# A two-layer graph network: VectorE's next early one-hot ahead of the update's pre-activation, and the last sums by target every second step

## Chip, cores and metric

One core of a Trainium2 chip. The metric is the device time of one execution in microseconds, as the median of several runs. Engines are named as in the profile: PE is TensorE (PEld its weight loads), DVE VectorE, ACT ScalarE, POOL GpSimd, SP SyncE.

## What is computed

Two layers on a graph of 6250 nodes with 128 features and 106,250 edges, sorted by their target. The first layer sums gated messages of the sources at each target, runs a GRU update, and normalizes over the nodes; the second sums the edges' own features by target and by source, projects them, and normalizes each node.

```
att = sigmoid(xs @ W_att[:d] + xd @ W_att[d:] + b_att)
messages = (xs @ W_msg + b_msg) * att
aggregated = segment_sum(messages, dst)
r = sigmoid(i_r + h_r); z = sigmoid(i_z + h_z); n = tanh(i_n + r * h_n)
h_new = (1.0 - z) * n + z * x
x = layernorm(x + gamma * (h_new - mean) * rsqrt(var + BN_EPS) + beta)
new_nodes = x @ W_node.T + segment_sum(edge_attr, dst) @ W_incoming.T \
          + segment_sum(edge_attr, src) @ W_outgoing.T + glob_proj + bias
x = layernorm(x + new_nodes)
```

Here xs and xd are x at the source and the target of an edge; i_ and h_ are the thirds of aggregated @ W_ih.T + b_ih and of x @ W_hh.T + b_hh.

## The kernel before

Each engine has its program written out by hand and they meet on semaphores; the order on an engine is the order of the code.

Sums are matrix products with one-hot matrices that VectorE makes by comparing numbers. The edges go in 104 chunks of 1024 (NC). For each chunk SP loads the edge features into one of five slots (load_next, L429), which waits until the slot's scatter is over and until the sum of the chunk five before it is done. GpSimd then scatters the rows by source into a buffer in DRAM with eight indirect DMAs (L550). TensorE sums the chunk by target (sum_in, L1374; eight matmuls of line 1323), from a one-hot made by find_in (L1025), and VectorE adds the result to acc_in (add_in, L1038). There is one bank for it, so the sum of chunk c waits for the addition of chunk c - 1.

The long first part goes over 45 panels of nodes in 315 units and computes the messages' sums. Chunks 4 to 90 are summed in it at fixed units (the table sums_at). The chunks that don't fit, 91 to 103, are "late": the table sums_late gives each a step of the update, 25 (GS) meaning behind the last step.

By source the sum is made from the scattered rows, once they are in DRAM. The "early" part of it (chunks under 60) runs in 48 pieces of half a block pair, e = 0 to 47. Pieces 0 to 25 stand beside the last panels. Pieces 26 to 47 stand in the update, one in each of the steps t = 0 to 21. A piece e consists of
- load_early (L605), a 528 KB load that ScalarE issues (L613) when the sum of piece e - 2 is done, into one of two slots;
- find_early (L1032), VectorE's one-hot for it (L1036, 1024 columns), in a single buffer, so it waits for the sum of piece e - 1 beside its load;
- sum_early (L1395), TensorE's eight matmuls (L1404); ahead of an even piece a matmul with zeros opens the bank (L1393), and waits for ScalarE's copy of the pair before (keep_early, L619).

The update is the GRU in 25 steps of 250 nodes. In step t:
- TensorE makes the gates (gru_gates, L1455; lines 1461 to 1464), then the early sum of piece 26 + t, then the sums of the late chunks of t.
- ScalarE issues load_early for piece 28 + t, copies a finished pair, makes the reset and update gates of step t + 1 (L674, L675), stores the pair, and makes the tanh of step t (L679).
- VectorE makes the pre-activation (gru_pre, L1085 and L1087, one step ahead), the early one-hot of the next piece, and then the mix of step t and its statistics (gru_mix, L1092 to L1099). The one-hots and additions of late chunks (late_sums, L1101) stand ahead of the pre-activation.

The gates of step t wait for the pre-activation of step t - 2, whose banks they take; ScalarE's gates of step t wait for the mix of step t - 2.

Behind the update ScalarE loads acc_out, the early part of the sum by source, back from DRAM (L697, 3136 KB). When all sums are added, VectorE and TensorE count what the fast path left out, and only then general_done (L1188) lets SP issue the loads for the last part (L485, "back loads", about 1 MB each). In it the rest of the sum by source and the projections run.

A profile counts a float32 matmul twice, so eight matmuls of a sum show as x16.

## Time and profile before

| | us |
|---|---|
| median of 3 runs | 2001.51 |
| lowest and highest run | 1987.06, 2014.68 |
| the profiled execution | 2006.53 |
| its span, first to last instruction | 2004.7 |

Times in the rows are microseconds from the start of the span, durations marked ns nanoseconds. Busy time counts an engine's instructions. "Idle before" is the time an engine stood before an instruction, followed by what ended it; "issue" is time in which nothing that the profile shows was waited for. PEclk is TensorE's granted clock: 1.00 is 2.4 GHz, 0.50 is 1.2 GHz, and a value between is a mean over time at the two levels. The chain of work that ended last is followed back from the last instruction; each row has start, duration and what ran.

### The profile page before, as it was taken

How to read it: one execution, taken by the hardware profiler on the slowest of the kernel's cores; microseconds unless marked ns; L12 is line 12 of the kernel's file. 1: busy time of each engine (PE TensorE's matmuls, PEld its weight loads, DVE VectorE, ACT ScalarE, POOL GpSimd, SP SyncE). 2: the span in 40 equal slices, each digit the busy share in tenths (PEclk: the TensorE clock that was granted, in tenths of full speed). 3: DMA queues.
4: the chain of work that ended last, by engine and by line, in shares of the span. 5: the costliest groups of instructions: out<-in, count | busy, mean ns of one | idle time of the engine just before them, and what ended most of it. 6: DMA issues, size and time to landing. Idle time of an engine off the chain costs nothing.

```text
span 2004.7 us, 28788 instructions
## 1 busy us (share of the span) xinstructions
PE 1499.7 (75%) x10377; PEld 1363.8 (68%) x10377; DVE 1241.1 (62%) x2305; ACT 771.5 (38%) x2442; POOL 924.7 (46%) x964
## 2 busy tenths in 40 slices
PE   4364657767877888777778688887888776677997
PEld 3253546766767777676777678886877666666997
DVE  8173535655757767566568567775766244445887
ACT  0061424535545555354555445554542011110122
POOL 3637264445556556655455654554555432230000
PEclk9556768877888988687889889887988888878999
DMA  5183233333344434222222234332433633336674
GB/s 148 43 207 103 67 83 98 100 100 100 109 106 134 126 108 112 63 75 74 74 78 84 83 97 129 95 118 91 120 116 102 215 103 112 113 113 231 214 233 126
DMA packets 259077, 230.61 MB, mean 115 GB/s; under 512 B 21596, under 2 KB 227042, under 8 KB 258290
## 3 DMA queue, kind: packets, MB, share of 16 engines
q1 hardware_dynamic: 188356, 125.50, 21.9%
q0 software_dynamic: 27264, 57.60, 8.9%
q10 hardware_dynamic: 43310, 45.61, 8.3%
q8 instruction: 85, 1.39, 0.3%
q14 instruction: 62, 0.51, 0.1%
HBM read 136.32 MB, written 92.30 MB: 114 GB/s over the span
## 4 chain that ended last, share of the span: by engine, by line
PE 54%; issue 15%; DVE 14%; ACT 7%; another core or an unknown queue 7%; DMA 1%; DVEq 0%; ACTq 0%
PE ps L1427 24%; PE ps L1323 8%; ACT panels L581 7%; PE ps L1515 5%; PE ps L1416 5%; PE ps L1404 5%; DVE hots_all L1009 3%; DVE panels L1022 2%; DVE hot_all L1036 1%; DMA ea_all<-by_src 1%; PE ps L1461 1%; PE ps L1462 1%; DVE place L886 1%; PE ps L1366 1%
## 5 line engine op out<-in xcount | busy, mean ns | idle before, releaser
L550 POOL DMA_INDIRECT by_src<-ea_all,scatter_all x832 | 870.6, 1046 | 851.1 <-DMA ea_all<-in_edge_attr 488.4
L581 ACT ACTIVATE panels<-b_ring,table_all 128x140 f32<-128x140 f32 x2205 | 685.5, 398 | 713.1 <-remote 431.0
L1427 PE MATMUL ps<-panels,table_all 128*128 128x140 f32 x4410 | 693.7, 311 | 159.4 <-issue 138.8
L1427 PEld LDWEIGHTS ps<-panels,table_all 128*128 128x128 f32 x4410 | 636.5, 214 | 192.3 <-issue 189.4
L1022 DVE TENSOR_TENSOR panels<-panels,ps 128x980 f32<-128x980 f32 x315 | 366.5, 1168 | 367.5 <-remote 207.1
L1009 DVE TENSOR_TENSOR hots_all<-tab_all 128x984 bf16<-128x984 bf16 (+1 forms) x632 | 302.2, 537 | 0.0
L1323 PE MATMUL ps<-hot_all,ea_all 128*128 128x72 f32 x1664 | 247.6, 303 | 63.4 <-issue 52.1
L1323 PEld LDWEIGHTS ps<-hot_all,ea_all 128*128 128x128 f32 x1664 | 237.5, 221 | 74.0 <-issue 73.0
L1416 PE MATMUL ps<-hots_all 128*128 128x245 bf16 x1260 | 209.2, 288 | 84.1 <-issue 53.9
L1416 PEld LDWEIGHTS ps<-hots_all 128*128 128x128 bf16 x1260 | 126.1, 104 | 124.3 <-issue 107.2
L1404 PE MATMUL ps<-hot_all,ea_all 128*128 128x128 f32 x768 | 117.5, 309 | 65.7 <-DVE hot_all L1036 43.8
L1404 PEld LDWEIGHTS ps<-hot_all,ea_all 128*128 128x128 f32 x768 | 107.0, 218 | 75.3 <-DVE hot_all L1036 49.0
L1085 DVE SCALAR_TENSOR_TENSOR hots_all<-ps,b_hh_sb,hots_all 128x250 f32<-128x250 f32 x25 | 11.9, 477 | 124.1 <-ACT hots_all L674 103.5
L876 DVE TENSOR_TENSOR ranks_all<-onehot,ps 128x1568 f32<-128x1568 bf16 x26 | 46.4, 1784 | 57.8 <-remote 38.8
L1036 DVE TENSOR_TENSOR hot_all<-ps,ea_all 128x1024 f32<-128x1024 f32 x48 | 58.5, 1218 | 38.0 <-remote 26.5
L1028 DVE TENSOR_TENSOR hot_all<-ps,rel 128x576 f32<-128x576 f32 x104 | 77.6, 747 | 0.2 <-issue 0.2
L1515 PE MATMUL ps<-hot_all,ea_all 128*128 128x128 f32 x544 | 66.9, 282 | 3.4 <-DVE hot_all L1199 3.2
L1515 PEld LDWEIGHTS ps<-hot_all,ea_all 128*128 128x128 f32 x544 | 64.1, 197 | 5.9 <-DVE hot_all L1199 5.6
L1515 PE MATMUL ps<-ranks_all,ea_all 128*128 128x128 f32 x546 | 65.2, 277 | 3.4 <-DVE ranks_all L1199 3.2
L1515 PEld LDWEIGHTS ps<-ranks_all,ea_all 128*128 128x128 f32 x546 | 62.4, 192 | 5.8 <-DVE ranks_all L1199 5.8
L674 ACT ACTIVATE hots_all<-ps,b_gate 128x250 f32<-128x250 f32 x25 | 11.7, 470 | 122.8 <-PE ps L1464 107.5
L1366 PE MATMUL ps<-w_msg_sb,panels 128*128 128x132 f32 (+1 forms) x98 | 21.1, 389 | 36.1 <-DVE table_all L950 26.3
(210 smaller groups left out, 1029.1 us busy)
## 6 DMA issues: line engine op xcount, KB each, us to landing
ea_all<-in_edge_attr SPq DMA_DIRECT2D x104, 512.0 KB
ea_all<-by_src ACTq DMA_DIRECT2D x48, 528.0 KB
ea_all<-by_src SPq DMA_DIRECT2D x24, 1056.0 KB, 5.0
by_src<-zero SPq DMA_DIRECT2D x42, 528.0 KB
by_src<-ea_all,scatter_all POOLq DMA_INDIRECT x832
ea_all<-by_src SPq DMA_DIRECT2D x12, 792.0 KB, 4.8
messages<-table_all SPq DMA_DIRECT2D x1, 3168.0 KB
b_ring<-b_dram ACTq DMA_DIRECT2D x45, 70.0 KB
```

The source lines that it names most:

```text
L550: pool.indirect_dma_start(by_src if c >= LATE_CHUNK else by_src[0:BASE + REST], bass.IndirectOffsetOnAxis(ap=scatter_all[:, c, j:j + 1], a ...
L581: last = nc.scalar.activation(panel[u % 2][:, h], b_ring[:, u % B_RING], ACT.Sigmoid, bias=table[:, h, P:P + 1])
L876: v.tensor_tensor(ranks.rearrange("p (k j) b -> p k j b", j=TPC), by_chunks, rank_bank.unsqueeze(2).to_broadcast([P, SLOTS, TPC, NB]), ALU ...
L1009: last = v.tensor_tensor(o[:, w:w + UNIT].rearrange("p w (q t) -> p w q t", t=2), no.rearrange("p (q t) -> p q t", t=2).unsqueeze(1).to_br ...
L1022: v.tensor_tensor(o, o, c_bank[n % 2].rearrange("p w (h d) -> p w h d", d=WT), ALU.mult).then_inc(weighted, 1)
L1028: v.tensor_tensor(in_hot[:, c % 2], numbers[:, 0:SPAN].unsqueeze(1).to_broadcast([P, TPC, SPAN]), rel[:, c].unsqueeze(2).to_broadcast([P, ...
L1036: v.tensor_tensor(early_hot, every(numbers), tiles(early_rows[:, e % 2, :, P]), ALU.is_equal).then_inc(early_hot_made, 1)
L1323: last = mm(bank, values[:, j, 0:P], weights[:, j, :], start=(j == 0), stop=(j == n - 1))
L1404: last = mm(early_bank[:, w * P:(w + 1) * P], early_rows[:, s, j, 0:P], early_hot[:, j], start=False, stop=(k >= PAIRS_BESIDE and s == 1 a ...
L1416: last = mm(c_bank[n % 2][:, w], lo_hot[k % 2][:, at], q_hot[k % 2][:, at, 0:HQ], start=True, stop=True)
L1427: last = mm(agg_bank, table[:, h, 0:P], panel[uu % 2][:, h], start=(h == 0 and uu + 1 < EARLY_PANEL), stop=(h == NB - 1))
L1515: last = mm(out_bank[g % 2][:, w * P:(w + 1) * P], back_rows[:, i % BACK_SLOTS, j, 0:P], back_hot[i % 2][:, j], start=False, stop=(i == un ...
```

## The change

Two edits. In VectorE's loop over the steps, find_early for the next piece moves from behind gru_pre of step t + 1 to the head of the turn, ahead of late_sums and gru_pre. And in the table of late chunks the step is two times the number of late chunks before it, instead of three. Before, the 13 chunks have the steps 0, 3, 6, ..., 24 and then four times 25; now 0, 2, 4, ..., 24.

```diff
@@ -374,7 +374,7 @@
             if n < NUNITS:
                 sums_at.setdefault(n, []).append(c)
             else:
-                sums_late.setdefault(min(GS, sum(map(len, sums_late.values())) * 3), []).append(c)
+                sums_late.setdefault(min(GS, sum(map(len, sums_late.values())) * 2), []).append(c)
@@ -1110,11 +1110,11 @@
             find_early(2 * PAIRS_BESIDE)
             gru_pre(0, first_gru)
             for t in range(GS):
+                if 2 * PAIRS_BESIDE + t + 1 < 2 * PAIRS:
+                    find_early(2 * PAIRS_BESIDE + t + 1)
                 if t + 1 < GS:
                     late_sums(t + 1)
                     gru_pre(t + 1, first_gru)
-                if 2 * PAIRS_BESIDE + t + 1 < 2 * PAIRS:
-                    find_early(2 * PAIRS_BESIDE + t + 1)
                 gru_mix(t, first_gru)
```

VectorE's order, from the pre-activation of step 0 to that of step 2, before (L1036 is the early one-hot; L1092 to L1099 are the mix):

```order
L1087 TENSOR_TENSOR hots_all<-hots_all,ps 128x250
L1085 SCALAR_TENSOR_TENSOR hots_all<-ps,b_hh_sb,hots_all 128x250
L1087 TENSOR_TENSOR hots_all<-hots_all,ps 128x250
L1036 TENSOR_TENSOR hot_all<-ps,ea_all 128x1024
L1092 TENSOR_TENSOR hots_all<-panels,hots_all 128x250
L1095 TENSOR_TENSOR hots_all<-hots_all 128x250
L1097 TENSOR_TENSOR panels<-hots_all 128x250
L1099 BN_STATS stats<-panels 128x6
L1085 SCALAR_TENSOR_TENSOR hots_all<-ps,b_hh_sb,hots_all 128x250
```

The same place now (L1028 is the one-hot of a late chunk):

```order
L1087 TENSOR_TENSOR hots_all<-hots_all,ps 128x250
L1036 TENSOR_TENSOR hot_all<-ps,ea_all 128x1024
L1085 SCALAR_TENSOR_TENSOR hots_all<-ps,b_hh_sb,hots_all 128x250
L1087 TENSOR_TENSOR hots_all<-hots_all,ps 128x250
L1092 TENSOR_TENSOR hots_all<-panels,hots_all 128x250
L1095 TENSOR_TENSOR hots_all<-hots_all 128x250
L1097 TENSOR_TENSOR panels<-hots_all 128x250
L1099 BN_STATS stats<-panels 128x6
L1036 TENSOR_TENSOR hot_all<-ps,ea_all 128x1024
L1028 TENSOR_TENSOR hot_all<-ps,rel 128x576
```

The early one-hot has moved ahead of the pair L1085 and L1087 and of the late chunk's one-hot.

TensorE's order at the end of the update, the gates of the last step and what follows them, before (L1323 is the sum of a late chunk, eight matmuls each; L1485 begins the count):

```order
L1461 MATMUL ps<-panels,w_ih_sb 128x250
L1462 MATMUL ps<-panels,w_hh_sb 128x250
L1463 MATMUL ps<-panels,w_ih_sb 128x250
L1464 MATMUL ps<-panels,w_hh_sb 128x250
L1323 MATMUL ps<-hot_all,ea_all 128x72 x40
L1485 MATMUL ps<-ones,n_left 1x1 x2
```

and now:

```order
L1461 MATMUL ps<-panels,w_ih_sb 128x250
L1462 MATMUL ps<-panels,w_hh_sb 128x250
L1463 MATMUL ps<-panels,w_ih_sb 128x250
L1464 MATMUL ps<-panels,w_hh_sb 128x250
L1323 MATMUL ps<-hot_all,ea_all 128x72 x8
L1485 MATMUL ps<-ones,n_left 1x1 x2
```

Five chunks' sums stood behind the last gates, one stands there now; the other four are in the steps before.

## Rows read from the trace of the kernel before

**Rows 1.** The page, part 1: busy time, share of the span and instructions of each engine.
```profile
PE 1499.7 (75%) x10377; PEld 1363.8 (68%) x10377; DVE 1241.1 (62%) x2305; ACT 771.5 (38%) x2442; POOL 924.7 (46%) x964
```

**Rows 2.** Busy time by stretch: us; PE, PEld, DVE, ACT, POOL (instructions); PEclk, DMA share, GB/s.
```profile
1589.40:1771.65 182.25, 128.46 (x713) 113.63 (x712) 81.61 (x161) 29.47 (x73) 56.74 (x60) 0.90 0.36 108
1771.65:1804.40 32.75, 26.00 (x133) 24.09 (x131) 13.56 (x35) 4.55 (x11) 8.19 (x8) 0.70 0.37 135
1787.50:1804.00 16.50, 14.62 (x64) 13.95 (x64) 2.98 (x8) 0.00 (x0) 1.94 (x2) 0.50 0.38 154
1819.00:1990.00 171.00, 163.52 (x1398) 156.67 (x1397) 135.62 (x325) 29.25 (x71) 0.00 (x0) 1.00 0.66 213
```

**Rows 3.** Groups of instructions from 1589.4 to 1771.65: busy, mean ns | idle before, releasers.
```profile
L550 POOL DMA_INDIRECT by_src<-ea_all,scatter_all x56 | 55.7, 994 | 119.2 <-DMA ea_all<-in_edge_attr 104.3 <-issue 14.9
L1404 PE MATMUL ps<-hot_all,ea_all 128*128 128x128 f32 x337 | 55.2, 330 | 53.8 <-DVE hot_all L1036 43.8 <-issue 10.0
...
L1036 DVE TENSOR_TENSOR hot_all<-ps,ea_all 128x1024 f32<-128x1024 f32 x21 | 25.6, 1218 | 0.0
```

**Rows 4.** The chain of work that ended last, the update: start us, us, what.
```profile
1587.43 1.98 PE ps L1404 x16
...
1605.28 2.05 PE ps L1404 x16
1607.33 0.42 PE ps L1461 x2
...
1609.44 0.44 PE ps L1464 x2
1609.90 0.48 ACT hots_all L674
...
1611.25 1.23 DVE hot_all L1036
1612.52 2.05 PE ps L1404 x16
1614.57 1.74 PE ps L1323 x16
...
1621.55 3.44 PE ps L1404 x16
...
1769.60 2.05 PE ps L1404 x16
```

**Rows 5.** Timeline of VectorE, one mix (its first and its last instruction).
```profile
1612.38 0.41 DVE L1092 TENSOR_TENSOR hots_all<-panels,hots_all 128x250 f32<-128x250 f32 x1
...
1613.73 0.42 DVE L1099 BATCH_NORM_STATS2 stats<-panels 128x6 f32<-128x250 f32 x1
```

**Rows 6.** Line 1393 in the update: duration ns min/median/max, first and last start.
```profile
L1393 PE MATMUL ps<-zero x10: 277/278/278, 1602.6 to 1759.6; 1*128 1x256 bf16 x10
```

**Rows 7.** The same chain, the end of the update.
```profile
1786.48 0.32 DVE stats L1099
...
1787.85 3.67 PE ps L1323 x16
...
1800.36 3.67 PE ps L1323 x16
...
1807.23 5.40 DMA ea_all<-by_src
```

**Rows 8.** Timeline around three loads, and the issue row of the last (us to landing).
```profile
1599.52 0.38 ACTq L613 DMA_DIRECT2D ea_all<-by_src  x1
...
1773.47 0.54 SPq L427 DMA_DIRECT2D ea_all<-in_edge_attr  x1
...
1778.37 1.16 POOL L550 DMA_INDIRECT by_src<-ea_all,scatter_all  x1 [15.22 <-DMA ea_all<-in_edge_attr]
...
1783.62 0.33 ACTq L697 DMA_DIRECT2D table_all<-early_dram  x1
...
table_all<-early_dram ACTq DMA_DIRECT2D x1, 3136.0 KB, 10.9
```

## The prediction

> **What bounds the kernel now.** I read the busy line first, then the stretches, then the groups of the stretch around the change, then its chain of waits. TensorE is the busiest engine with 75% of a 2004.7 us span and VectorE follows with 62% [rows 1]; neither number says what the change is worth, since it touches only the update steps and the few sums behind them. Two stretches matter. From the end of the first early sum of the update (1587.43 + 1.98 = 1589.41) to the end of the last (1769.60 + 2.05 = 1771.65) pass 182.25 us for 21 steps [rows 2, 4]. From there to the last addition of a chunk, at 1804.4, pass 32.75 us [rows 2].
>
> In the first stretch TensorE stands still for 53.8 us before 21 of the early sums, and mostly the releaser is the early one-hot (L1036) [rows 3]. The chain shows why. Gates end at 1609.44 + 0.44 = 1609.88; ScalarE makes the reset gate, VectorE the pre-activation, and only then, at 1611.25, the one-hot; the early sum starts at 1612.52 [rows 4]. That is a hand-over of 2.64 us, 1.37 us of it ahead of the one-hot. But the one-hot needs only its rows and the end of the early sum before it (its buffer is single), which was at 1607.33. All of it could lie under the gates. VectorE's one-hot never waits for its rows: 21 of them, no idle time before any [rows 3].
>
> A step without a chunk's sum takes 1612.52 - 1605.28 = 7.24 us, one with it 1621.55 - 1612.52 = 9.03 [rows 4], both at a granted clock of 1.00, the 2.4 GHz level. 21 steps with 7 sums (t = 0, 3, ..., 18) would be 21 x 7.24 + 7 x 1.79 = 164.6 us; the other 17.7 us go with a granted clock of 0.90 [rows 2].
>
> **Edit one, the one-hot ahead.** No instruction is added or removed. find_early(e+1) stands before late_sums and gru_pre of the same turn. Gates take 1607.33 to 1609.88, 2.55 us, and the one-hot 1.27 us with its hand-over [rows 4]; where a chunk's one-hot follows it, that one has 576 columns for 1024, by an estimate from the 1.23 us some 0.7 us, and its small addition; together still under 2.55, so the cover holds. What is late next is VectorE's own round. From the end of gates: 1.37 us until the pre-activation is done, 1.77 us of mix (1612.38 to 1613.73 + 0.42 [rows 5]), 1.27 us of one-hot, together 4.4 us. TensorE needs in that time an early sum (2.05) and the next gates (2.55), 4.6 us, and 1.79 us more where a chunk is summed. So TensorE remains the bound, by 0.2 us in a plain step and 2 us in one with a sum. The opening matmul (L1393) takes 0.28 us [rows 6] once a pair, until now inside the wait; it becomes exposed.
>
> The new wait for rows is the price that the trace doesn't show. VectorE may now stand in find_early before gru_pre, and behind it stand late_sums, gru_pre and gru_mix, for which ScalarE and the gates two steps later wait. A load is issued at the end of sum e, and its one-hot must be ready when sum e+2 starts. With a pair of steps of 11.25 us (below) the rows may land 11.25 - 2.05 - 1.27 - 0.05 = 7.9 us after the issue. Bound from above: in the trace a load issued at 1599.52 was used at 1611.25 without a wait, so at most 11.7 us. From below: nothing, and the nearest row of the other kind is a 512 KB edge load, issued at 1773.47 and scattered from at 1778.37, 4.9 us, where the early load is 528 KB [rows 8]. I take 4.9, hence no cost. ScalarE's issue of the load still follows the same early sum.
>
> **Edit two, every second step.** The 13 late chunks (91 to 103) now sit at t = 0, 2, ..., 24 and none behind the loop; before nine sat inside and four behind. In the first stretch the sums become 11 (t = 0 to 20), four more. The stretch at full clock: 21 x (7.24 - 2.65) + 11 x 1.79 + 11 x 0.28 = 96.4 + 19.7 + 3.1 = 119.2 us. A pair is 2 x 4.59 + 1.79 + 0.28 = 11.25 us. The clock is a choice. It was 0.90 with idle time in every step, 1.00 over 171 us in which TensorE was 96% busy, but 0.50 in the stretch of the last sums, which was 89% busy [rows 2]. With the idle time gone I take 0.96: 119.2 / 0.96 = 124.2 us. **Gain: 182.25 - 124.2 = 58.0 us** (63 at a clock of 1.00, 50 at 0.90).
>
> Of this clock the Trainium skill says in "TensorE: Matmul & The Clock Gate", "HAM oscillation — how this bites in real kernels", that idle gaps between groups of matmuls drop it to the lower level and that steady work keeps it up. By it the stretch would be 119.2 us and the time 5 us under mine; the 0.50 of a stretch that was 89% busy is why I don't take it whole.
>
> The end: the last step's statistics end at 1786.48 + 0.32 = 1786.80, and only then four sums run alone, one each 4.17 us from 1787.85 to 1804.03, at the 1.2 GHz level [rows 2, 7]. Now the last one (t = 24) follows the last gates. TensorE's path from the last early sum is three gates and two sums, 3 x 2.55 + 2 x 1.79 = 11.2 us, under VectorE's 1786.80 - 1771.65 = 15.15; add 0.35 us for the last addition. So 15.5 us instead of 32.7: **gain 17.2 us** (between 15 and 17.7).
>
> Something comes back. The 3136 KB load of acc_out is issued by ScalarE at 1783.62, as long after the last early sum as it will be then (12.0 us), and lands after 10.9 us [rows 8], at +22.9. Today the first back load goes out at 1807.23 [rows 7], +35.6; then it goes at 35.6 - 17.2 = +18.4, so they share the engines for 4.5 us. **Cost: 3 us** (0 to 4.5).
>
> POOL needs 8 x (0.99 + 0.27) = 10.1 us a chunk (55.7 us busy and 14.9 idle at issue over 56 [rows 3]), less than a pair. Chunk c is loaded after sum c - 5, so after the first sum of the update chunks 96 to 103 are left: 81 us of scatters beside a stretch of 124. No cost.
>
> Sum: the profiled execution's own 2006.5 us (span 2004.7 and 1.8 around it) - 58.0 - 17.2 + 3 = 1934.3. Its time lies 5.0 us over the median of the runs, 2001.5, so I give 1930 for the median.
>
> **The rivals.**
> *The clock stays at 0.90.* For it: the lower level while 89% busy. Against: the upper one at 96%. The stretch is 132.4 us, 8 more: 1938.
> *VectorE's round takes over.* Its margin in a plain step is 0.2 us, and ScalarE's load issue and copies stand in the same round. If it is 0.9 us too long in each of the 10 plain steps: 7 to 9 us more, 1938.
> *The rows come late.* The same traffic in two thirds of the time raises a DMA share of 0.36 [rows 2] to some 0.5. A pair bound by them is the landing + 1.23 + 2.05 + 0.1. At 9.8 us, midway from 7.9 to 11.7, 10.5 pairs of 13.2 us make 138.6 us, 14 more: 1944. At 11.7, 34 more: 1964.
> *The order changes nothing.* The one-hot waits for something that ends with the gates, the hand-over stays; then four more sums in the loop cost 7 us and the end gives 17: 1994. Against it: its only waits are for its rows and the early sum.
> *Slower.* VectorE, stuck before the pre-activation, makes the loop a round trip of load, one-hot and sum: from a landing of 15.3 us a pair takes 18.7 us and all is lost, at 19.1 us it is 2% slower, 2042. The place would be the wait ahead of L1036. The 11.7 us of the trace speaks against it, at a lower DMA share.
>
> A page rule bears on the scatters. Row first: a DMA_INDIRECT has a mean of 994 ns over 56 [rows 3]. The Trainium skill, "GPSIMD Engine Reference", "1. Specifications", has GpSimd share its SBUF interfaces with VectorE, with contention when VectorE reads two SBUF inputs, as mix does; a denser loop could stretch them. They have 40 us to spare, so the time would need scatters half as long again before it moved; by the rule it stays 1930, and 1938 to 1944 if they also slow the rows.
>
> **How the numbers follow.** Forecast 1930: 0.54. Clock 1938: 0.20. VectorE's round 1938: 0.08. Late rows at 1944: 0.08, at 1964: 0.05. No effect of the order, 1994: 0.02. Slower: 0.03. A measurement can tell about 2%, 40 us, from no change: 1961 is the border. Faster takes the first four, 0.90; same 0.07; slower 0.03. The forecast's low end is a clock of 1.00, no shared DMA and a median 8 us off as the runs before scatter (1987 to 2015): 1914. Upwards the range takes in the clock, VectorE's round and the middle of the late rows with the same scatter: 1956.
>
> **What would show it.** Right: idle time before L1404 falls from 53.8 us to under 8; the one-hot starts within 0.1 us of the early sum's end and L1085 follows it with a wait for the gates; a pair of steps takes 11.3 us; the stretch is 119 to 130 us; one group of L1323 behind the last gates instead of five; the first back load takes longer than 5.40 us. Wrong: idle time before L1036 that a DMA ends (late rows), L1404 still waiting for L1036 (VectorE's round), a clock under 0.92 in the loop, or back loads that give more than 5 us back.

## The result and the profile after

Ten runs of each kernel in turn gave a median of 1960.1 us for the changed kernel and 2016.95 us for the one before: a ratio of 0.9799, with a 95% interval from 0.973 to 0.987. (Ratios with an interval are taken over the runs of each kernel within 1.5% of its fastest; the quotient of the two medians is 0.972.) The direction of the forecast was right. The median is 30 us over the 1930 forecast and 4 us over 1956, the upper end of the range. The profiled execution, with 1945.8 us (span 1944.0), lies inside the range.

The busy line of the page, and the stretches of the update. The columns are as in [rows 2]. The first stretch is the loop, from the end of the first early sum (1583.55) to the end of the last (1726.09). The second goes on to the last addition:

```profile
PE 1493.6 (77%) x10377; PEld 1354.5 (70%) x10377; DVE 1239.3 (64%) x2305; ACT 771.4 (40%) x2442; POOL 926.7 (48%) x964
```
```profile
1583.55:1726.09 142.54, 119.78 (x775) 109.34 (x775) 82.09 (x164) 28.81 (x73) 63.78 (x68) 0.95 0.49 146
1726.09:1741.75 15.66, 11.38 (x68) 10.06 (x67) 12.04 (x33) 4.55 (x11) 0.00 (x0) 0.98 0.24 80
```

Against [rows 2] the loop fell from 182.25 us to 142.54 (forecast 124.2), at a granted clock of 0.95 (forecast 0.96). The tail fell from 32.75 us to 15.66 (forecast 15.5). All of the miss inside the update is thus in the loop. TensorE is idle there for 142.54 - 119.78 = 22.8 us.

The groups of the loop that answer to [rows 3] and [rows 6]:

```profile
L550 POOL DMA_INDIRECT by_src<-ea_all,scatter_all x64 | 62.9, 983 | 58.2 <-DMA ea_all<-in_edge_attr 39.2 <-issue 19.1
...
L1404 PE MATMUL ps<-hot_all,ea_all 128*128 128x128 f32 x336 | 45.3, 292 | 12.7 <-DVE hot_all L1036 12.7
...
L1036 DVE TENSOR_TENSOR hot_all<-ps,ea_all 128x1024 f32<-128x1024 f32 x21 | 25.4, 1210 | 5.4 <-remote 4.1 <-PE ps L1404 0.8 <-issue 0.5
...
L1393 PE MATMUL ps<-zero 1*128 1x256 bf16 x10 | 2.9, 289 | 9.6 <-ACT early_ring L619 9.6
```

The wait for the one-hot fell from 53.8 us to 12.7; under 8 was forecast. No DMA ends an idle time of L1036, so the rows of the early loads are not late. New is the word "remote" as a releaser. It means that the semaphore moved at a moment at which the profile knows no instruction that ended.

The waits of the same stretch (engine, line waited for: us in total, times, longest):

```profile
ACT hots_all L674 <- remote: 59.9, 7, 9.9
DVE hots_all L1085 <- ACT hots_all L674: 47.5, 11, 6.9
ACT hots_all L674 <- PE ps L1464: 39.9, 10, 11.1
...
PE ps L1404 <- DVE hot_all L1036: 12.7, 6, 2.5
...
ACT early_ring L619 <- remote: 6.4, 1, 6.4
```

L674 is ScalarE's reset gate. It waits for the step's gates on TensorE, and for the mix of two steps before. In the kernel before all 21 of its waits ended with L1464, the last gates matmul:

```profile
ACT hots_all L674 <- PE ps L1464: 103.6, 21, 9.4
```

Now seven end with "remote".

One such place in the timeline (start us, us, what, idle time before it):

```profile
1624.44 0.58 PE L1464 MATMUL ps<-panels,w_hh_sb 128*128 128x250 f32 x2
...
1624.86 1.95 PE L1404 MATMUL ps<-hot_all,ea_all 128*128 128x128 f32 x16
...
1627.97 0.47 ACT L674 ACTIVATE hots_all<-ps,b_gate 128x250 f32<-128x250 f32 x1 [9.63 <-remote]
...
1635.11 0.37 ACTq L613 DMA_DIRECT2D ea_all<-by_src  x1
...
1635.18 1.23 DVE L1036 TENSOR_TENSOR hot_all<-ps,ea_all 128x1024 f32<-128x1024 f32 x1 [4.09 <-remote]
...
1635.58 0.38 ACT L619 ACTIVATE early_ring<-ps 128x256 f32<-128x256 f32 x1 [6.39 <-remote]
...
1636.02 0.39 PE L1393 MATMUL ps<-zero 1*128 1x256 bf16 x1 [6.67 <-ACT early_ring L619]
```

The gates end at 1624.44 + 0.58 = 1625.02, and L674 starts 2.95 us later. The mix of two steps before had ended at 1621.9. The early sum ends at 1624.86 + 1.95 = 1626.81. Three things wait for that end on two engines: the next load (L613), the next one-hot (L1036) and the copy of the finished pair (L619). All start 8.3 us later, within half a microsecond of each other. TensorE, whose next sum needs L619, loses 6.67 us at this one place. So TensorE's work is over, by the profile's model, and its completion is seen late. Below this is called a held completion.

The trace also records the moment of each semaphore update, and I set these against the ends of the instructions that make them. Updates that the trace lacks are left out, and the counts below go from the first early sum of the update to the last addition, so over loop and tail. In the changed kernel 20 of 56 completions of TensorE are held by more than 0.3 us, 60.2 us in all, and all 20 lie in the loop. The longest is 11.4 us. In the kernel before it is 4 of 56, 2.0 us in all. In the changed kernel POOL's last scatter starts at 1700.6, and of the 17 completions after it only the first is held, by 1.6 us. VectorE's and ScalarE's are nowhere held in these stretches.

The end of the update, from the chain of work that ended last, which answers to [rows 7]:

```profile
1740.71 0.32 DVE stats L1099
...
1744.60 7.83 DMA ea_all<-by_src
```

The first back load goes out 18.5 us after the last early sum (forecast 18.4) and takes 7.83 us instead of 5.40. That is 2.4 us given back; 3 were forecast.

### The profile page after: what moved, and what is told of

The parts are those of the page before. It is cut to its first block, busy times and chain, and to the rows that moved or that the text cites. A ratio compares the mean times of both kernels' runs of the same rounds, so it can differ in the third digit from the quotient of the medians.

```text
span 1944.0 us, 28788 instructions
## 1 busy us (share of the span) xinstructions
PE 1493.6 (77%) x10377; PEld 1354.5 (70%) x10377; DVE 1239.3 (64%) x2305; ACT 771.4 (40%) x2442; POOL 926.7 (48%) x964
## 4 chain that ended last, share of the span: by engine, by line
PE 47%; DVE 17%; issue 13%; another core or an unknown queue 12%; ACT 9%; DMA 2%; DVEq 1%; ACTq 0%
PE ps L1427 22%; ACT panels L581 8%; PE ps L1323 6%; PE ps L1515 5%; PE ps L1416 5%; DVE hots_all L1009 3%; PE ps L1404 3%; DVE panels L1022 3%; DMA ea_all<-by_src 1%; DVE place L886 1%; DVE hot_all L1028 1%; PE ps L1366 1%; PE ps L1535 1%; DVE ranks_all L876 1%
## 5 line engine op out<-in xcount | busy, mean ns | idle before, releaser
L1427 PE MATMUL ps<-panels,table_all 128*128 128x140 f32 x4410 | 704.2, 313 | 164.1 <-issue 144.9
L1323 PE MATMUL ps<-hot_all,ea_all 128*128 128x72 f32 x1664 | 241.3, 300 | 45.7 <-issue 37.8
L1323 PEld LDWEIGHTS ps<-hot_all,ea_all 128*128 128x128 f32 x1664 | 232.1, 218 | 56.2 <-issue 54.7
L1404 PE MATMUL ps<-hot_all,ea_all 128*128 128x128 f32 x768 | 107.9, 294 | 20.9 <-DVE hot_all L1036 12.7
L1404 PEld LDWEIGHTS ps<-hot_all,ea_all 128*128 128x128 f32 x768 | 100.4, 207 | 27.5 <-DVE hot_all L1036 13.8
L1036 DVE TENSOR_TENSOR hot_all<-ps,ea_all 128x1024 f32<-128x1024 f32 x48 | 58.3, 1215 | 52.9 <-remote 39.3
L1028 DVE TENSOR_TENSOR hot_all<-ps,rel 128x576 f32<-128x576 f32 x104 | 77.6, 747 | 0.0
L1515 PE MATMUL ps<-hot_all,ea_all 128*128 128x128 f32 x544 | 66.5, 281 | 3.2 <-DVE hot_all L1199 3.0
L1515 PEld LDWEIGHTS ps<-hot_all,ea_all 128*128 128x128 f32 x544 | 63.8, 196 | 5.7 <-DVE hot_all L1199 5.4
L1085 DVE SCALAR_TENSOR_TENSOR hots_all<-ps,b_hh_sb,hots_all 128x250 f32<-128x250 f32 x25 | 11.9, 475 | 78.9 <-ACT hots_all L674 73.4
L674 ACT ACTIVATE hots_all<-ps,b_gate 128x250 f32<-128x250 f32 x25 | 11.8, 470 | 124.0 <-remote 59.9
L739 ACT ACTIVATE hots_all<-hots_all 128x128 f32<-128x128 f32 x49 | 20.3, 483 | 73.5 <-DVE hots_all L1265 73.5
```

The costliest lines, as they stand in the source:

```text
L1028: v.tensor_tensor(in_hot[:, c % 2], numbers[:, 0:SPAN].unsqueeze(1).to_broadcast([P, TPC, SPAN]), rel[:, c].unsqueeze(2).to_broadcast([P, ...
L1036: v.tensor_tensor(early_hot, every(numbers), tiles(early_rows[:, e % 2, :, P]), ALU.is_equal).then_inc(early_hot_made, 1)
L1323: last = mm(bank, values[:, j, 0:P], weights[:, j, :], start=(j == 0), stop=(j == n - 1))
L1404: last = mm(early_bank[:, w * P:(w + 1) * P], early_rows[:, s, j, 0:P], early_hot[:, j], start=False, stop=(k >= PAIRS_BESIDE and s == 1 a ...
L1427: last = mm(agg_bank, table[:, h, 0:P], panel[uu % 2][:, h], start=(h == 0 and uu + 1 < EARLY_PANEL), stop=(h == NB - 1))
L1515: last = mm(out_bank[g % 2][:, w * P:(w + 1) * P], back_rows[:, i % BACK_SLOTS, j, 0:P], back_hot[i % 2][:, j], start=False, stop=(i == un ...
```

## Experiments

Theory one: scatters in flight hold TensorE's completions, and the closer order turns that into 18 us more than forecast. Rivals: VectorE's round is too long by itself, or loads and stores are late in their queues. All times of the loop below are from one profiled execution each, from the end of the first early sum of the update to the end of the last. Ratios are taken against runs of the kernel before on the same chip. Lines shift by a few between kernels.

### Each edit alone

Only the one-hot moved (late chunks again at every third step):

```diff
-                sums_late.setdefault(min(GS, sum(map(len, sums_late.values())) * 2), []).append(c)
+                sums_late.setdefault(min(GS, sum(map(len, sums_late.values())) * 3), []).append(c)
```

> Edit one alone: the one-hot ahead, late chunks at every third step as before. The changed kernel's loop (end of the first early sum to end of the last) took 142.5 us where 124.2 was forecast. If the 18 us come from TensorE's results being seen late while POOL's scatters run, then the same scatters meet the same gates here: loop 142.5 less four sums of 1.79, 133 to 140 us, idle before L1404 some 10 us, tail 32.7 as before, time 0.976 to 0.981 of before. If it is VectorE's own round that is too long, the plain steps, now 14 instead of 10, each lose: loop again about 142. If the loss comes with the added chunk sums, the loop is 119 to 122 us.

Only the chunks at every second step (the one-hot again behind the pre-activation):

```diff
             for t in range(GS):
-                if 2 * PAIRS_BESIDE + t + 1 < 2 * PAIRS:
-                    find_early(2 * PAIRS_BESIDE + t + 1)
                 if t + 1 < GS:
                     late_sums(t + 1)
                     gru_pre(t + 1, first_gru)
+                if 2 * PAIRS_BESIDE + t + 1 < 2 * PAIRS:
+                    find_early(2 * PAIRS_BESIDE + t + 1)
```

> Edit two alone: late chunks every second step, the one-hot behind the pre-activation. Loop 182.25 plus four sums of 1.79, 186 to 191 us; from the last early sum to the last addition 15.5 instead of 32.7; 3 us back in the loads. Time 0.995 to 0.998 of before (7 to 10 us faster). By every theory the same, except that one in which the added sums are what costs: then it is slower than before.

Loop and tail of the first:

```profile
1616.98:1735.58 118.60, 109.88 (x712) 98.15 (x712) 80.53 (x158) 29.22 (x73) 50.87 (x56) 1.00 0.55 163
1735.58:1771.61 36.03, 27.45 (x132) 25.13 (x131) 14.81 (x39) 4.54 (x11) 12.71 (x13) 0.71 0.37 133
```

and of the second:

```profile
1625.19:1825.82 200.63, 145.85 (x776) 130.47 (x775) 84.86 (x169) 29.47 (x73) 64.01 (x68) 0.85 0.35 104
1825.82:1842.72 16.90, 12.62 (x68) 11.05 (x67) 9.97 (x27) 4.55 (x11) 0.00 (x0) 0.90 0.21 75
```

Edit one alone has a median of 1979.3 us beside 2038.9 for the kernel before, a quotient of 0.971. Its four runs, from 1944.0 to 1985.8 us, give no interval. The same quotient of medians is 0.972 for both edits, and 0.951 in their repetition below, so the kernels' times don't tell what edit two adds. Loop and tail together take 154.6 us; both edits together take 142.5 + 15.7 = 158.2. So edit two, put on top of edit one, brought nothing in the loop and tail of these two executions. It takes 20 us from the tail and puts 24 into the loop, where four sums at full clock are worth 7. The loop itself came out better than I had expected (118.6 for 133 to 140): I had scaled it from 142.5. The sparser chunks hardly avoid holds: 18 completions of this loop are held, 51 us in all for 60. But the longest is 5.2 us for 11.4, and the holds cost the loop less. By the step times found below, a loop with seven sums would take 21 x 4.32 + 7 x 1.78 + 10 x 0.40 = 107.2 us without them, so they cost some 11 us here, and 28 with both edits.

Edit two alone is slower than before: 1.0225, interval 1.011 to 1.034, where 0.995 to 0.998 was expected. The tail gain is there (16.9 for 32.75). The loop takes 200.6 us for the expected 186 to 191; 0.90 had been its clock in [rows 2], and 0.85 is it here. Loop and tail come to 217.5 us, beside 215.0 in the profile of before. That accounts for little of the 2%. The first early sum ended at 1625.2 us for 1589.4, behind code that the edit doesn't touch; why, stays open. Of its completions 6 are held, 6.2 us in all, though 64 scatters run beside its loop, as in the changed kernel. With the closer chunks alone, then, few completions come to be held, and with the pauses gone many.

### The scatters taken away

The scatters of chunks 96 to 103 are those that run beside the update. Without them (waits counted accordingly):

```diff
                 pool.wait_ge(ea_loaded[s], 16 * (c // EA + 1))
+                if c >= 96:
+                    continue
                 for j in range(TPC):
```

> The changed kernel with POOL's scatters of the last eight chunks (96 to 103) left out, so the rows of these edges are missing from the result. Theory one, TensorE's completions are seen late while scatters run: loop 119 to 128 us instead of 142.5, idle before L1404 under 4 us (12.7 now), and ScalarE's reset gate (L674) starts within 0.1 us of the end of its gates at every step. Theory two, VectorE's round is too long by itself: 140 to 143 us, L1404 still waits for L1036. Theory three, late rows because of the load's queue: 138 to 143. Time by theory one 1925 to 1933, by the others 1940 to 1948 for the profiled run.

The same edit to the kernel before:

> The kernel before, with the scatters of the last eight chunks left out, so these rows are missing from the result. In its loop only 4 of 56 completions of TensorE were late, by 2 us in all, so if late completions are the cause, the scatters cost it nothing there: loop 175 to 190 us as before (182.2), only the clock moves it. If scatters slow the steps in another way than by late completions (VectorE's or ScalarE's memory accesses), it falls by 10 us or more.

The stretch, the early sums and the waits of ScalarE in the changed kernel without these scatters (L1407 and L677 stand for L1404 and L674):

```profile
1620.31:1734.69 114.38, 114.38 (x775) 105.14 (x775) 81.71 (x164) 29.45 (x73) 0.91 (x4) 1.00 0.50 144
```
```profile
L1407 PE MATMUL ps<-hot_all,ea_all 128*128 128x128 f32 x336 | 41.9, 278 | 0.0
```
```profile
ACT hots_all L677 <- PE ps L1467: 75.4, 21, 5.6
```

and the kernel before without them:

```profile
1597.05:1779.40 182.35, 128.57 (x712) 113.46 (x712) 81.49 (x161) 29.47 (x73) 0.79 (x4) 0.90 0.30 87
```

This settles the first question. In the changed kernel TensorE is busy for 114.38 us of 114.38. No completion of 59 is held, and all 21 waits of the reset gate end with the gates. VectorE's round, with the margin of 0.2 us that I had given it, never stops TensorE once (L1407 above has no idle time before it). The loads of early rows and the stores run as before. Both rivals fall. Each pair of steps takes 6.10 + 4.72 = 10.82 us. In the kernel before the same scatters cost its loop nothing: 182.35 us without them, 182.25 with. The whole kernel took 1955.5 us, but its first early sum of the update ended at 1620.3 us for 1583.6, behind unchanged code, so only the stretch can be compared.

### What about the scatters does it

The same 64 tiles (64 x 128 rows x 528 bytes, 4.3 MB; the 34 MB in the text below is a slip) written without scattering, from SyncE's queue:

```diff
+            def write_out(c):
+                ...
+                    sp.dma_start(elsewhere[first:first + P], ea[:, s, j, :]).then_inc(written, 16)
```

> The changed kernel with the scatters of the last eight chunks replaced by ordinary writes of the same 64 tiles of 528-byte rows from SyncE's queue into another array of DRAM, so these rows are missing from the result. If what delays TensorE's results is the scattering itself (POOL's indirect transfers), the loop is 119 to 128 us as without scatters. If it is any such traffic of 34 MB in small rows, the loop stays at 138 to 145 us and L674 still starts late in two thirds of the steps.

and from POOL's own queue:

```diff
+                    if c >= 96:
+                        first = ((c - 96) * TPC + j) * P
+                        pool.dma_start(elsewhere[first:first + P], ea[:, s, j, :]).then_inc(scattered[s], 16)
+                        continue
```

> The changed kernel with the scatters of the last eight chunks replaced by ordinary writes of the same tiles, but still issued by POOL on its queue; these rows are missing from the result. SyncE's writes of the same bytes left the loop at 114.38 us. If POOL's part in making a transfer is what delays TensorE's completions, the loop is 130 to 150 us here too, with late starts of L674. If it is the scattered addresses or the index read of the indirect form, the loop is 114 to 118 us with no late completion.

Then indirect transfers, but to rows in sequence:

```diff
+                        pool.indirect_dma_start(elsewhere, bass.IndirectOffsetOnAxis(ap=in_order[:, c - 96, j:j + 1], axis=0),
+                                                ea[:, s, j, :], None).then_inc(scattered[s], 16)
```

> The changed kernel with the last eight chunks still written by POOL's indirect transfers, but to rows that follow each other in another array, by indices made at the start; these rows are missing from the result. POOL's ordinary writes of the same bytes left no completion late and the loop at 114.38 us. If it is the indirect form (reading the indices, making a transfer from them), the loop is 132 to 150 us again. If it is the scattered addresses in DRAM, it is 114 to 118 us.

and the same with 16 bytes of each row (`ea[:, s, j, 0:4]`):

> As the kernel with indirect writes to consecutive rows (loop 152.9 us), but of 16 bytes of each row instead of 528, so the last eight chunks' rows are missing from the result. POOL issues as many indirect transfers with as many indices; the bytes fall to a thirty-third. If the making of an indirect transfer (indices, one descriptor a row) is what piles up: loop 130 to 155 us again. If it is the data: 114 to 118 us.

The loop in these four kernels, each its own row: SyncE's writes, POOL's writes, ordered indirect rows, small indirect rows:

```profile
1612.31:1726.69 114.38, 114.38 (x776) 105.14 (x775) 81.72 (x164) 29.52 (x73) 1.10 (x4) 1.00 0.69 182
```
```profile
1615.49:1729.88 114.39, 114.39 (x776) 105.15 (x775) 81.65 (x164) 29.46 (x73) 34.96 (x68) 1.00 0.62 182
```
```profile
1615.56:1768.47 152.91, 129.81 (x776) 117.04 (x775) 82.33 (x164) 29.16 (x73) 64.25 (x68) 0.89 0.46 136
```
```profile
1639.56:1782.72 143.16, 127.47 (x775) 116.62 (x775) 82.08 (x164) 29.00 (x73) 63.53 (x68) 0.90 0.50 116
```
```profile
ACT hots_all L681 <- remote: 48.1, 5, 10.5
```

With ordinary writes the DMA engines are busier (0.69 and 0.62 for 0.49), and nothing is held. With indirect ones 15 of 56 (62.9 us in all) and 18 of 54 (38.6 us) completions are held, and the loop is as long as in the changed kernel or longer, whether the rows lie in sequence and whether they have 528 bytes or 16. So it takes neither the traffic nor scattered addresses nor many bytes to hold completions, though with 16 bytes the holds are shorter, 3.8 us at most for 11.5. What the kernels with holds share is the indirect form, on which POOL spends 983 ns each in the changed kernel, and 540 ns on an ordinary one. Each of these is one execution.

### The changed kernel once more, and a second one-hot

> The changed kernel again, on the chip of the runs beside it, so that the loop can be compared within one chip. By the theory that TensorE's completions come late while POOL's scatters run: loop 135 to 150 us (142.5 before this), in most steps at which scatters run L674 starts more than 1 us after the end of its gates, and none after POOL's last scatter. If 142.5 was a chance of one execution, it is 114 to 120.

```diff
+                in_update = e > 2 * PAIRS_BESIDE
-                    dve.wait_ge(early_summed, e)
+                    dve.wait_ge(early_summed, e - 1 if in_update else e)
-                v.tensor_tensor(early_hot, every(numbers), ...
+                v.tensor_tensor(second_hot if in_update and e % 2 else early_hot, every(numbers), ...
```

> The changed kernel with a second buffer for the early one-hot in odd pieces of the update, so that VectorE waits for the end of the sum before last and not of the last. Nothing is left out. If late completions do their harm mainly through the one-hot (completion of sum e seen late, one-hot e + 1 late, TensorE idle before L1404, 12.7 us there), the loop falls to 120 to 132 us and the time by 8 to 20 us against the changed kernel. If they harm through the gates (L674 late, so mix late, so the gates two steps later), the loop stays at 136 to 145 and the idle time moves to L1461.

The repetition gave a loop of 141.2 us with 17 of 56 completions held, so 142.5 was no chance. On that chip the ratio to before was 0.970 (0.958 to 0.983). The second one-hot buffer gave 0.977 (0.962 to 0.993), and its loop was 149.4 us with 74 us held. TensorE's idle time before the early sums fell from 12.7 us to 4.4, but 10.0 us remain before the opening matmul, which waits for the copy of a finished pair, and only 2.5 us before the gates, where I had expected it. More buffering on VectorE's side doesn't help: the copy, the next load and ScalarE's gates wait for held completions as well.

### Does it need matmuls that follow at once?

In the kernel before TensorE pauses for 2.64 us behind its gates in each step, and there hardly anything is held. If it were the following matmuls that delay a completion, TensorE could wait for its own:

```diff
                 mm(new_h_bank[q], w_hh_sb[:, 2 * P:], xT_sb[:, nodes], start=True, stop=True).then_inc(gru.gates_ps, 1)
+                pe.wait_ge(gru.gates_ps, t + 1)
```

> The changed kernel, with TensorE waiting for the completion of its own gates before it goes on to the early sum; nothing is left out. In the kernel before TensorE stood idle there and its gates' completion was never late. Theory one, a completion is late only when further matmuls follow at once: L674 follows its gates within 0.1 us in every step, the loop is 118 to 132 us, 10 to 20 us of time gained. Theory two, the scatters hold up completions whatever follows: the same waits now stop TensorE too, the loop is 145 to 165 us.

> As the kernel with a wait behind the gates, and TensorE also waits for its own completion behind each early sum and each late chunk's sum of the update; nothing is left out. Theory one (late only when matmuls follow): no completion late by more than 0.3 us, loop 114.4 plus some 54 short pauses of 0.1 us, 117 to 124 us. Theory two (late whatever follows): 150 to 175 us.

> As before it, and in the panels too: a wait for its own completion behind each count, each chunk's sum, each part of a panel's sum and each early sum; nothing is left out. In the panels over half of TensorE's completions were late by 3 us on average while scatters ran. Theory one: the span to the first early sum of the update (1583.55 us) falls by 20 to 100 us although some 600 pauses are added. Theory two: it grows by 20 us or more.

The loop took 162.7, 181.0 and 187.9 us, and in the last the first early sum of the update ended at 1885 us, some 300 later. The medians were 2015.7, 2029.1 and 2293.0 us, beside 2074.0 for the kernel before on that chip. Completions are still held: 65.6, 30.4 and 30.2 us in all in the three loops, with 60.2 us in the changed kernel. So it doesn't take a matmul that follows at once, though with waits behind every group the sum is half as large, and now TensorE stands still for the holds as well. Not all of the added time is theirs. Behind the last scatter, where nothing is held, a pair of steps of the second kernel takes 12.21 us for 10.82 (its early sums start at 1770.48 and 1782.69). In the third, how much of the 300 us is the price of the waits themselves wasn't told apart. One hold in the kernel with waits behind every group of the update (L1408 is its early sum):

```profile
1645.17 2.05 PE L1408 MATMUL ps<-hot_all,ea_all 128*128 128x128 f32 x16
...
1645.88 0.97 POOL L550 DMA_INDIRECT by_src<-ea_all,scatter_all  x1 [0.30 <-issue]
...
1648.42 0.97 POOL L550 DMA_INDIRECT by_src<-ea_all,scatter_all  x1 [0.30 <-issue]
...
1651.03 0.37 ACTq L613 DMA_DIRECT2D ea_all<-by_src  x1
...
1651.10 1.23 DVE L1036 TENSOR_TENSOR hot_all<-ps,ea_all 128x1024 f32<-128x1024 f32 x1 [3.03 <-remote]
```

The sum ends at 1647.22, and is seen at 1651.0, after the last of a burst of eight scatters. The burst had begun at 1639.45, and the gates and sums in its first half were on time. In places the scatters' own packets are late too. In the changed kernel those of three scatters leave together from 1597.54 us on, and the completion of a chunk's sum that had ended at 1596.11 is seen at 1597.55. That suggested something that fills up during a burst, not something that each scatter does.

### Fewer scatters in flight

```diff
                 for j in range(TPC):
+                    if c >= 96 and j >= 1:
+                        pool.wait_ge(scattered[s], 16 * (TPC * (c // EA) + j))
```

> The changed kernel, POOL waiting for each scatter of the last eight chunks to land before it issues the next; nothing is left out. A scatter alone lands 2.1 us after its start, so a chunk takes some 17 us and 64 scatters 140 us. Theory A, completions are held up because scatters pile up (the held ones end late in a burst of eight, as the delayed packets do): no completion held by more than 0.5 us, loop 114.4 to 118 us, and the last scatter lands after the loop, 5 to 20 us late for the back loads. Theory B, each scatter by itself holds TensorE's completions: loop 135 to 150 us again.

The same with `c >= 96 and j in (2, 4, 6)`, with `c >= 96 and j in (3, 6)`, and for all chunks with `j in (2, 4, 6)` and `j == 4`. The limit is within a chunk; the first scatters of the next chunk don't wait for the last of this one:

> The same with a wait ahead of every second scatter of the last eight chunks, two in flight: some 3.4 us for two, 14 us a chunk, 109 us for 64. Nothing is left out. Theory A: loop 114 to 124 us, time 15 to 28 us below the changed kernel's. Theory B: 135 to 150 us, no gain.

> The changed kernel, POOL waiting ahead of the fourth and the seventh scatter of each of the last eight chunks until those before have landed, so at most three of a chunk in flight. Nothing is left out. With two in flight the loop was 114.38 us, but the last scatter started 29 us after the last early sum, so the back loads came about 10 us late. If three are few enough: loop 114 to 118 us, last scatter earlier by some 10 us than with two, time 0 to 10 us below it. If the pile begins at three: completions held up again by some us, loop 118 to 130.

> The same for all 104 chunks. Nothing is left out. A chunk's scatters then take 14 us where the panels give 15 to 16 us a chunk. Theory A: completions held in the panels fall from some 735 us in all to under 300, and the first early sum of the update ends 20 to 100 us earlier than 1583.55. Theory B, or POOL becoming the bound of the panels: the same or up to 40 us later.

> One wait per chunk, ahead of its fifth scatter, for all 104 chunks. Nothing is left out. Waiting by twos in the panels took the completions held there from 782 us (243 of 650) to 50 us (53 of 652), but POOL then was the bound of the panels and the time 5% over before. With one wait a chunk takes some 12.5 us of POOL, under the 15 us a chunk of the panels. If four in flight are few enough: held completions under 400 us and the first early sum of the update ends 10 to 60 us before 1583.55. If not: as in the changed kernel, or later by POOL's waits.

The loop with bursts of one, two and three, a row of each kernel:

```profile
1599.47:1713.85 114.38, 114.38 (x776) 105.14 (x775) 81.73 (x164) 29.57 (x73) 34.30 (x38) 1.00 0.53 163
```
```profile
1548.98:1663.36 114.38, 114.38 (x775) 105.14 (x775) 81.72 (x164) 29.57 (x73) 50.39 (x55) 1.00 0.57 173
```
```profile
1638.42:1753.85 115.43, 114.52 (x775) 105.14 (x775) 82.17 (x164) 29.40 (x73) 60.29 (x65) 1.00 0.61 178
```

With bursts of one nothing is held, with two it is 2 of 54 (1.2 us), with three 6 of 54 (11.5 us); in bursts of eight it was 20 of 56 (60 us). The loop is 114.4, 114.4, 115.4 and 142.5 us. Theory B, that each scatter holds completions by itself, is out.

Theory A, a pile, needs care. From a scatter's start to the end of its last packet pass 2.1 us in the median of the changed kernel, and POOL starts one each 1.28 us. So by the packets of their queue never more than three are under way at once, and three for 11 us of its loop. With bursts of three it is 13 us, with bursts of two 3 us. Of POOL's ordinary writes up to five were under way, with nothing held. It isn't the number in flight, then, that tells 11.5 us of holds from 60. What these kernels differ in is how many scatters follow each other without a wait, and with it their spacing; what builds up in such a burst, no run shows. One at a time the scatters end too late, the last one starting at 1793.4, 80 us after the last early sum, and the profiled run takes 1993.0 us. Two at a time leave the start of the last one 29 us after the last early sum, and the part behind the last addition is 212 us instead of 202. The ratios to before are 0.954 (0.941 to 0.968) with two and 0.9635 (0.9535 to 0.9735) with three, each on its own chip. These intervals overlap, and both overlap the 0.958 to 0.983 of the changed kernel's second measurement, so which of the three is best isn't settled by the ratios. In the loop it is: 28 us fewer.

Then the panels. In the kernel before ScalarE's longest waits there, from 300 to 1589 us, end with "remote", and so do many of VectorE's:

```profile
ACT panels L581 <- remote: 350.1, 61, 17.1
...
DVE panels L1022 <- remote: 174.4, 36, 14.4
```

The waits of the changed kernel from 300 us to the first early sum of the update:

```profile
ACT panels L581 <- remote: 338.2, 56, 18.4
ACT panels L581 <- PE ps L1427: 239.2, 97, 10.2
DVE panels L1022 <- remote: 194.3, 38, 18.5
```

with two in flight for all chunks:

```profile
ACT panels L583 <- PE ps L1429: 652.5, 111, 18.0
POOL by_src L552 <- DMA by_src<-ea_all,scatter_all: 591.1, 225, 7.6
PEld ps L1325 <- DMA ea_all<-in_edge_attr: 340.1, 61, 12.3
...
ACT panels L583 <- remote: 3.1, 2, 1.6
```

and with one wait a chunk, four and four:

```profile
POOL by_src L552 <- DMA by_src<-ea_all,scatter_all: 259.0, 79, 7.6
ACT panels L583 <- PE ps L1429: 242.9, 76, 9.6
ACT panels L583 <- remote: 190.6, 51, 10.5
...
DVE panels L1024 <- remote: 117.1, 41, 7.7
```

The panels have the same trouble, in both kernels alike: before the update some 250 of 650 completions are held, about 800 us in all. These sums are rough. Some updates are missing from the trace, and where several held ones lie close together, another way to assign them to instructions gives nearly twice as much, again the same for both. Bursts of two end it (55 of 682, 51 us), but now POOL waits 591 us for its scatters, TensorE's weight loads wait 340 us for edge loads, and the kernel takes 1.053 of before (1.038 to 1.068). With one wait a chunk the holds remain (283 of 634, 654 us), but are shorter: from 200 us on some 30 last over 5 us instead of 45, and the sum of the long ones is about half. POOL's idle time behind edge loads all but goes, 11.1 us for 351.3 in the changed kernel, while it now waits 259.0 us for its own scatters. How much of the gain comes from the shorter holds and how much from this isn't told apart. The first early sum of the update ends at 1440.4 us, where I had expected 10 to 60 us less than 1583.6. The median is 1783.4 us beside 2050.8 for the kernel before: a ratio of 0.871, interval 0.862 to 0.879. Its busy line:

```profile
PE 1453.8 (81%) x10377; PEld 1347.6 (75%) x10377; DVE 1241.0 (69%) x2305; ACT 771.7 (43%) x2442; POOL 934.6 (52%) x964
```

It is the whole computation, with one wait a chunk added to the changed kernel, and its gain is far larger than the change's. Its own loop is 130.5 us with 23 of 57 held, 66.8 us in all and 6.0 at most, so bursts of four still hold completions; four a chunk ahead of 96 and two behind wasn't run. The edit also moves the chunks' rows to DRAM at other times in the panels, and no run has the panels without any scatter, so there the holds are a likely cause and not a shown one.

## Why the prediction missed, step by step

*What bounds the loop.* Right. TensorE stood still for a one-hot that it could have had earlier, and moving it took that wait from 53.8 us to 12.7. The order of the steps is as forecast, and the rows were never late.

*The work of the loop, 119.2 us.* Too high. The runs without holds give 114.38. A plain step takes 4.32 us, where I had 7.24 - 2.65 = 4.59. A chunk's sum adds 1.78 (forecast 1.79) and the opening 0.40 (0.28), ten times where I had counted eleven: 21 x 4.32 + 11 x 1.78 + 10 x 0.40 = 114.3. I had read an early sum as 2.05 us from the chain. In the kernel without these scatters such a sum lasts 1.95 us, but the next gates start 1.78 us after its start, so the end of the one lies under the start of the other:

```profile
1656.95 1.95 PE L1407 MATMUL ps<-hot_all,ea_all 128*128 128x128 f32 x16
1658.73 0.59 PE L1464 MATMUL ps<-panels,w_ih_sb 128*128 128x250 f32 x2
```

*The clock, 0.96.* Measured 0.95, but for a reason that I didn't have: the idle time of the holds. Without them it is 1.00 through all 114.38 us. This is what the rule from the Trainium skill ("TensorE: Matmul & The Clock Gate", "HAM oscillation — how this bites in real kernels") had said, that gaps lower the clock and steady work keeps it up, and the trace agrees once the stalls are gone. The other rule of the Trainium skill that I weighed, that GpSimd and VectorE contend for SBUF ("GPSIMD Engine Reference", "1. Specifications"), shows in no row here: a scatter took 983 ns in the denser loop for 994.

*The step that failed: 119.2 / 0.96 = 124.2 us for the loop, as if nothing but TensorE's own work were in it.* Measured 142.54. The two errors have opposite signs: 124.2 - 114.4 = 9.8 us too much for the work and its clock, and 142.5 - 114.4 = 28.1 us too little for held completions. Of these 28.1 us TensorE stands idle for 22.8; in the other 5.4 it is busy for longer with the same work (119.78 us for 114.38), at a granted clock of 0.95 for 1.00. The sentence "So TensorE remains the bound, by 0.2 us in a plain step" took it that a completion is seen when the work ends, and "81 us of scatters beside a stretch of 124. No cost" weighed POOL's time and not what POOL's transfers do to others. The rival on VectorE's round had the right place (L1404 waiting for L1036, 12.7 us) and the wrong cause: without the scatters the same round never stops TensorE. That the margin was +0.2 us was luck: against the measured step of 4.32 us my round of 4.4 would have been too long. The round was overestimated, or the slack of the steps with a chunk's sum (6.10 us) carries it; which, stays open. The trace of before could have warned me. In its panels ScalarE's longest waits end with "remote", in a kernel of one core, which has no remote. I had read only the update's rows, where the word doesn't appear.

*Tail.* 17.2 us forecast, 32.75 - 15.66 = 17.1 measured. But on top of edit one the denser loop loses more to its holds, some 28 us for 11 (one execution each), and that took the gain back.

*Back load.* 3 us forecast, 2.4 measured.

*The sum.* For the profiled execution 1934.3 was forecast and 1945.8 measured: +18.3 in the loop, -5.9 since the panels ended earlier (1583.55 for 1589.41, in unchanged code), +0.2 in the tail, and -1.1 behind it, where 204.05 us stand for 202.1 + 3. The other 18.6 us of the miss are the step from the profiled execution to the median. I took 4.3 us off; the median is 14.3 us over it. The median of the kernel before moved in the same way, from 2001.5 in three runs to 2016.95 in ten, so three runs were too few for that step. Of the two failures neither alone would have put the median over 1956: with the loop at 124.2 us it would be some 18 us lower, and with a step of -4.3 us it would be 1941.5.

## What to carry to other kernels

Where GpSimd issues indirect transfers in bursts, look at who waits for TensorE: a "remote" releaser in a one-core kernel, or a consumer that starts microseconds after the matmul it needs, can be a completion seen late. Try a wait in GpSimd's queue for the first few to land before it issues more; how few is a balance, since bursts of two all but ended the holds and were 5% slower than the kernel before, while a single wait per eight was 13% faster than it. And when slack is taken out of a loop, price what lay in that slack: here, with 2.64 us of pause in each step, the same scatters had cost nothing.

## What the runs showed of the hardware

- While GpSimd's indirect transfers run, TensorE's completions are held, in the loop of the changed kernel for up to 11.4 us (12.9 in its repetition). VectorE's and ScalarE's are not. With bursts of one, two, three and eight 0, 2, 6 and 20 completions of the loop were held, though in all of these at most three transfers were under way by their packets.
- Ordinary writes of the same rows, from SyncE's or POOL's queue, hold none, at a DMA share of 0.69 and 0.62. Indirect writes of 16 bytes a row do, 18 of 54.
- The loop of the kernel before, with a pause of TensorE in each step, loses nothing to them: 182.25 us with the scatters and 182.35 without, 4 completions held. Its panels aren't spared. Pauses made by waiting for its own completion halve the holds (30.4 us for 60.2) but don't help the time (a loop of 181.0 us). What is shared between POOL's indirect transfers and TensorE's completions, and why the pauses of the kernel before protect it, no run here shows. Nor can the profile say whether the result or only its semaphore is late, as the ends of matmuls are modelled.
- The first early sum of the update ends at 1549 to 1643 us in kernels that issue the same instructions up to there, and at 1583.6, 1591.3 and 1615.5 us in three of them on one chip. Over 200 completions are held before it in each, so the holds are a likely cause of this scatter; that was not tried.
- In the kernel before packets of scatters are bunched too (those of three from 1654.80 us on), while its completions are on time.
